# Eight products of zeros instead of three ahead of the second layer's output, and new ones beside the first layer's start and update

## The chip, the cores and the metric

One Trainium2 chip, one core. The kernel is one program on that core, and the metric is the time of one execution on the device in microseconds. The core's engines have their own instruction streams: TensorE (PE) multiplies matrices, VectorE (DVE) and ScalarE (ACT) work on elements, GpSimd (POOL) and SyncE (SP) here mostly start DMA transfers. Engines wait for each other by semaphores, and an engine barrier stands between the blocks of the program. TensorE's clock has two levels, 2.4 GHz and 1.2 GHz; the profile shows which was granted.

## What is computed

Four graph layers over 3125 nodes with 64 features and 53125 edges, each a layer norm, a ReLU and a residual sum around a graph operation. The two that matter here, cut:

```python
# layer 0: two hops of attention over the edges, weighted by relation
h = relu(layernorm(x))
for _ in range(2):
    e = leaky_relu(sum((concat(emb[head], emb[tail]) @ W) * relation[type], -1), 0.2)
    alpha = segment_softmax(e, head)
    emb = segment_sum(emb[tail] * alpha, head) + emb
    emb = emb / max(norm(emb), 1e-12)
    res = 0.5 * res + emb
x = x + res

# layer 1: an edge network, summed by node and turned by one matrix
node_out = segment_sum(edge_v * sqrt(alpha), dst)     # 3125 x 576
x = x + node_out @ W_out                              # 576 x 64
```

## The kernel before

The nodes lie in 25 blocks of 128 (BLOCKS, one node a partition), the edges in 440 steps of 128, sorted by node. Each layer is a row of blocks of code (`nc.Block`), in which every engine has its own function; all engines meet at the end of a block, and the next block begins for all of them together. Inside a block each engine works in the order in which its lines are written; nothing is scheduled by a planner.

Three places of the program are concerned.

Layer 0 begins with the block `l0_start`: SyncE loads weights, TensorE forms two small 64 x 64 products (L464, L465, tile `l0ps_rw`) as soon as two of the loads are there, and VectorE does the layer norm over all 25 blocks (L200 to L208) and copies the result. Then come two hops. A hop begins with the tables (`layer0_tables`, block `l0t0` or `l0t1`): in seven groups, six of four node blocks and one of a single block, TensorE transposes the group (L523, one record for a node block), ScalarE copies the transposes out of PSUM (L539), and TensorE multiplies them by the relation matrices (L529, two records for a node block, as every fp32 product has). A group's products wait for its own copy, and the next group's transposes stand behind the products in TensorE's order, so only one group is under way on TensorE. Logits, a softmax by segments and weighted sums follow, and at the end of the hop the block `l0_update`: VectorE alone divides, adds, normalises and updates (L479 to L495), with one square root on ScalarE. TensorE has no function in that block. The second hop's tables come behind the first hop's update.

The weighted sums (`weighted_sums`) begin with 14 products of zeros on TensorE (L374), which clear the PSUM banks. Products of zeros stand at other places too: 16 at the end of layer 1's loop over the edges (L1782), three in layer 1's output (L1852) and four in layer 3's output (L1151).

Layer 1's output (`layer1_output`) takes the sums by node, `acc`, 128 x 25 x 576 and some columns more. VectorE scales five node blocks at a time (`scaled`: four multiplications of L1825 and one of L1827) and counts the semaphore `s_s`. For every node block TensorE transposes the 576 columns in five pieces (`turn`: four records of L1862, one of L1863), ScalarE copies them to SBUF (L1845, L1846), and TensorE multiplies the five pieces by `W_out` (L1873 and L1874: five products, ten records) into one of two PSUM banks, from which VectorE adds to `x` (L1835). TensorE's order is turn(0), then for each block turn(b+1) and the products of b. turn(0) waits for the load of `W_out` and for VectorE's first `scaled`; ahead of these waits stand the three products of zeros:

```python
for j in range(3):
    T.matmul(ps_t[j % 2][:]..., c.zeros[:, 0:P], c.zeros[:], start=True, stop=True)
pe.wait_ge(s_in, 32)
```

VectorE's order is scaled(0), then for each five blocks scaled of the next five and the five adds.

Layer 3's output (`l3_output`) is built in the same way and isn't changed: products of zeros, then groups of four node blocks with twelve transposes (L1147) and twelve 64-wide products (L1161, 24 records).

Of the kernel before, what the change touches and what calls it, by code (L numbers as in the profile page):

```python
# [15 lines left out]
F32 = mybir.dt.float32  # L16
# [9 lines left out]
N, E, D = 3125, 53125, 64  # L26
P = 128
BLOCKS = -(-N // P)
# [17 lines left out]
BANK = 512  # L46
# [47 lines left out]
def bc(ap, shape):  # L94
    return ap.broadcast_to(shape)
# [38 lines left out]
def program(nc, a, out):  # L134
    with ExitStack() as ctx:
# [56 lines left out]
        for layer in (layer0, layer1, layer2, layer3):  # L192
            layer(nc, c)
            renew()
# [194 lines left out]
def layer0(nc, c):  # L389

    sb, pb, sem, a = c.sb, c.pb, c.sem, c.a
    st = ExitStack()
    full = [P, BLOCKS, D]
    with st:
        G = sb("l0G", [P, STEPS, D], F32, st)
        L = sb("l0L", [P, STEPS, 1], F32, st)
        emb = sb("l0emb", full, F32, st)
        res = sb("l0res", full, F32, st)
        T1 = sb("l0T1", [P, BLOCKS, 3, D], BF16, st)
        K = Scratch(s=sb("l0K1", [D, P], F32, st), w=sb("l0K2", [P, P], F32, st))  # L400
        pick = sb("l0pick", [PARTS, 4, P], BF16, st)
        K3 = sb("l0K3", [P, 5, D], F32, st)
        RW = sb("l0RW", [D, 2 * D], F32, st)
        typ = sb("l0typ", [P, STEPS], F32, st)
        u = sb("l0u", [P, 4, W], F32, st)
        t = Scratch(s=sb("l0s", [P, BLOCKS], F32, st),
                    w=u[:].rearrange("p n f -> p (n f)")[:, 0:BLOCKS * D].rearrange("p (b d) -> p b d", d=D))

        s_w = sem("l0_weights"); s_v = sem("l0_v"); s_q = sem("l0_var"); s_r = sem("l0_root"); s_rw = sem("l0_rw")
        s_k = sem("l0_keys")  # L410
        with ExitStack() as once:
            WT = sb("l0WT", [D, 2 * D], F32, once)
            relT = sb("l0relT", [D, D], F32, once)
            wide = sb("l0K3f", [P, OUTER], F32, once)
            turn = sb("l0turn", [PARTS, 1], I32, once)
            turnF = sb("l0turnF", [PARTS, 1], F32, once)
            ps_rw = pb("l0ps_rw", [D, 2 * D], once)
            block = once.enter_context(nc.Block("l0_start"))

            @block.sync  # L420
            def _(sp):
                sp.dma_start(WT[:], a["l0_WT"]).then_inc(s_w, 16)
                sp.dma_start(relT[:], a["l0_relT"]).then_inc(s_w, 16)
                sp.dma_start(K.s[:, 0:D], a["l1_Wk1"]).then_inc(s_k, 16)
                sp.dma_start(K.s[:, D:P], a["l1_Wv1"]).then_inc(s_k, 16)
                for b in range(2):
                    sp.dma_start(K.w[0:D, b * D:(b + 1) * D], a["l1_Wk2"]).then_inc(s_k, 16)
                    sp.dma_start(wide[b * D:(b + 1) * D, :], a["l1_Wk3"][:, D:F1]).then_inc(s_k, 16)
                    sp.dma_start(K.w[D:P, b * D:(b + 1) * D], a["l1_Wv2"]).then_inc(s_k, 16)
                    sp.dma_start(K3[b * D:(b + 1) * D, 4, :], a["l1_Wk3"][:, 0:D]).then_inc(s_k, 16)  # L430
                sp.wait_ge(s_k, 16 * 10)

            @block.vector
            def _(dve):
                V = nc.vector
                v = Chain(dve, s_v)

                def root(ins):
                    ins.then_inc(s_q, 1)
                    dve.wait_ge(s_r, 1)  # L440
                v.link(V.tensor_copy(turn[:], c.iota_p[0:PARTS, :]))
                v.link(V.tensor_scalar(turn[:], turn[:], 7, None, ALU.bitwise_and))
                v.link(V.tensor_copy(turnF[:], turn[:]))
                v.link(V.tensor_scalar(pick[:].rearrange("p n (b d) -> p (n b) d", b=2),
                                       bc(c.iota[0:PARTS, 0:8].unsqueeze(2), [PARTS, 8, D]), turnF[:, 0:1], None, ALU.is_equal))
                dve.wait_ge(s_k, 16 * 10)
                for b in range(2):
                    v.link(V.tensor_copy(K3[b * D:(b + 1) * D, 0:4, :],
                                         wide[b * D:(b + 1) * D, :].rearrange("p (d c t) -> p t c d", c=4, t=2)[:, b, :, :]))
                v.link(V.tensor_copy(typ[:], c.recS[:, 0:STEPS, 2]))  # L450
                layernorm_relu(v, V, root, c.x, emb, t)
                v.link(V.tensor_copy(res[:], emb[:]))
                dve.wait_ge(s_rw, 1)
                v.link(V.tensor_copy(RW[:], ps_rw[:]))

            @block.scalar
            def _(act):
                act.wait_ge(s_q, 1)
                nc.scalar.activation(t.s[:], t.s[:], ACT.Sqrt).then_inc(s_r, 1)

            @block.tensor
            def _(pe):
                pe.wait_ge(s_w, 32)
                nc.tensor.matmul(ps_rw[:, 0:D], WT[:, 0:D], relT[:], start=True, stop=True)  # L464
                nc.tensor.matmul(ps_rw[:, D:2 * D], WT[:, D:2 * D], relT[:], start=True, stop=True).then_inc(s_rw, 1)  # L465

        for hop in range(2):
            layer0_tables(nc, c, f"l0t{hop}", emb, t.w, T1, RW)
            layer0_logits(nc, c, f"l0a{hop}", G, L, T1, typ, K.s, K.w, K3, pick, u, hop)
            segment_exp(nc, c, f"l0e{hop}", L, c.penS, 1)  # L470
            with nc.psum_tensor(f"l0ps{hop}", [P, 28, P], F32) as ps:
                weighted_sums(nc, c, f"l0s{hop}", "src", G, L, ps, entries=hop)
                s_v = sem(f"l0u{hop}"); s_q = sem(f"l0q{hop}"); s_r = sem(f"l0r{hop}")
                with nc.sbuf_tensor(f"l0agg{hop}", [P, BLOCKS, D + 1], F32) as agg, nc.Block(f"l0_update{hop}") as block:
                    @block.vector
                    def _(dve):
                        V = nc.vector
                        v = Chain(dve, s_v)
                        v.link(V.tensor_copy(agg[:], ps[:, 0:BLOCKS, 0:D + 1]))  # L479
                        den = agg[:, :, D:D + 1]  # L480

                        v.link(V.tensor_scalar(t.s[:].unsqueeze(2), den, 0.0, None, ALU.is_equal))
                        v.link(V.tensor_tensor(t.s[:].unsqueeze(2), den, t.s[:].unsqueeze(2), ALU.add))
                        v.link(V.reciprocal(t.s[:], t.s[:]))
                        v.link(V.tensor_tensor(agg[:, :, 0:D], agg[:, :, 0:D], bc(t.s[:].unsqueeze(2), full), ALU.mult))
                        v.link(V.tensor_tensor(emb[:], emb[:], agg[:, :, 0:D], ALU.add))
                        v.link(V.tensor_tensor(t.w[:], emb[:], emb[:], ALU.mult))
                        v.link(V.tensor_reduce(t.s[:], t.w[:], AX.X, ALU.add))

                        V.tensor_scalar(t.s[:], t.s[:], 1e-30, None, ALU.max).then_inc(s_q, 1)  # L490
                        dve.wait_ge(s_r, 1)
                        v.link(V.tensor_scalar(t.s[:], t.s[:], 1e-12, None, ALU.max))
                        v.link(V.reciprocal(t.s[:], t.s[:]))
                        v.link(V.tensor_tensor(emb[:], emb[:], bc(t.s[:].unsqueeze(2), full), ALU.mult))
                        v.link(V.scalar_tensor_tensor(res[:], res[:], 0.5, emb[:], ALU.mult, ALU.add))  # L495
                        if hop == 1:
                            v.link(V.tensor_tensor(c.x[:], c.x[:], res[:], ALU.add))

                    @block.scalar
                    def _(act):  # L500
                        act.wait_ge(s_q, 1)
                        nc.scalar.activation(t.s[:], t.s[:], ACT.Sqrt).then_inc(s_r, 1)
# [1282 lines left out]
def layer1_output(nc, c, acc):  # L1785

    sb, pb, sem, a = c.sb, c.pb, c.sem, c.a
# [3 lines left out]
    with ExitStack() as st:  # L1791
# [10 lines left out]
        block = st.enter_context(nc.Block(name))  # L1802

        @block.sync
        def _(sp):
            sp.dma_start(Wo[:, 0:4, :], a["l1_W_out"][D:F1, :].rearrange("(c p) o -> p c o", p=P)).then_inc(s_in, 16)
            sp.dma_start(Wo[0:D, 4, :], a["l1_W_out"][0:D, :]).then_inc(s_in, 16)
# [40 lines left out]
        @block.tensor  # L1848
        def _(pe):
            T = nc.tensor  # L1850
            for j in range(3):
                T.matmul(ps_t[j % 2][:].rearrange("p a f -> p (a f)"), c.zeros[:, 0:P], c.zeros[:], start=True, stop=True)  # L1852
            pe.wait_ge(s_in, 32)

# [713 lines left out]
```

## Time and profile before

| what | value |
|---|---|
| median of 3 runs | 4978.8 us |
| the three runs | 4940.62, 4983.69, 4978.8 us |
| the profiled execution | 4974.0 us |
| its span, first to last instruction | 4972.3 us |
| TensorE busy with products | 3460.7 us (70%) |
| VectorE busy | 3053.5 us (61%) |
| GpSimd busy | 2858.6 us (57%) |
| ScalarE busy | 1239.7 us (25%) |
| mean granted clock of TensorE | 0.804 of full |

How to read it: the profile is of one execution. The span is cut into stretches of different make, and the shares above are means over them; what a stage costs is read from that stage. Two views are used below.

The busy time by stretches has in each row the stretch in microseconds from the span's start, its length, then for TensorE's products (PE), its weight loads (PEld), VectorE, ScalarE and GpSimd the busy time and the number of records in brackets, then PEclk, the clock that TensorE was granted as a share of 2.4 GHz (0.50 is 1.2 GHz), and the share and rate of the DMA.

The instructions in order of time have in each row the start, the time from the first start to the last end, the engine, the line, the operation, the tiles as result <- operands, their shapes and the number of records; in square brackets how long the engine stood idle ahead of it and what ended that. A busy time includes the last record's tail, so a run of records is longer than their spacing times their number. PEq is TensorE's sequencer, here at a block's beginning.

### The profile page before, as it was taken

How to read it: one execution, taken by the hardware profiler on the slowest of the kernel's cores; microseconds unless marked ns; L12 is line 12 of the kernel's file. 1: busy time of each engine (PE TensorE's matmuls, PEld its weight loads, DVE VectorE, ACT ScalarE, POOL GpSimd, SP SyncE). 2: the span in 40 equal slices, each digit the busy share in tenths (PEclk: the TensorE clock that was granted, in tenths of full speed). 3: DMA queues.
4: the chain of work that ended last, by engine and by line, in shares of the span. 5: the costliest groups of instructions: out<-in, count | busy, mean ns of one | idle time of the engine just before them, and what ended most of it. 6: DMA issues, size and time to landing. Idle time of an engine off the chain costs nothing. (4 is left out here: it accounts for less than half of the span.)

```text
span 4972.3 us, 96575 instructions
## 1 busy us (share of the span) xinstructions
PE 3460.7 (70%) x19486; PEld 2276.3 (46%) x19487; DVE 3053.5 (61%) x7800; ACT 1239.7 (25%) x4444; POOL 2858.6 (57%) x3304
## 2 busy tenths in 40 slices
PE   3334323999978699997456666599999986656556
PEld 1333322444437344445445555355555572245555
DVE  8777763666657566666633333778777722266665
ACT  0000002223221122231000000488888810011111
POOL 0677741777756377775367676266666600077774
PEclk9999995888879688888755555699999958875887
DMA  1332222677740355551156666122333316422222
GB/s 25 59 58 54 55 55 73 200 203 203 203 87 0 80 131 129 130 127 14 27 157 167 164 163 160 34 72 75 73 72 72 70 43 290 195 53 52 52 51 35
DMA packets 529813, 492.49 MB, mean 99 GB/s; under 512 B 244776, under 2 KB 418630, under 8 KB 524486
## 3 DMA queue, kind: packets, MB, share of 16 engines
q1 hardware_dynamic: 284134, 297.94, 21.1%
q0 software_dynamic: 83712, 87.75, 10.4%
q10 hardware_dynamic: 161888, 105.92, 7.3%
q8 instruction: 28, 0.46, 0.0%
q14 instruction: 51, 0.42, 0.0%
HBM read 350.30 MB, written 140.94 MB: 99 GB/s over the span
## 5 line engine op out<-in xcount | busy, mean ns | idle before, releaser
L1204 POOL DMA_INDIRECT l3aY<-rows,l3src x440 | 425.9, 968 | 514.6 <-POOLq L114 380.9
L1660 ACT ACTIVATE l1vxs<-l1vxa,l1val 128x64 f32<-128x64 f32 x2640 | 649.0, 396 | 131.0 <-POOL l1vxa L1623 131.0
L2011 POOL DMA_INDIRECT recS_dram<-rbuf,idx x416 | 417.5, 1004 | 277.9 <-DVE idx L2184 167.5
L606 POOL DMA_INDIRECT l0a0R<-table,recS x440 | 426.8, 970 | 259.4 <-issue 127.6
L1430 POOL DMA_INDIRECT l1aR<-rows,l1src x440 | 427.1, 971 | 250.7 <-issue 130.5
L606 POOL DMA_INDIRECT l0a1R<-table,recS x440 | 423.3, 962 | 218.1 <-issue 128.5
L1751 PE MATMUL l1vps_s<-l1vY,l1vH 128*128 128x291 f32 x1760 | 492.1, 421 | 3.9 <-DMA l1vH<-l_onehots 3.2
L1305 PE MATMUL l3aps_s<-l3aY,l3aH 128*128 128x193 f32 x880 | 260.2, 461 | 232.0 <-DVE l3aY L1243 232.0
L2260 PE MATMUL ps_sel<-C,HT 128*128 128x25 f32 x832 | 197.8, 391 | 308.7 <-DVE Cc L2153 308.7
L1711 DVE TENSOR_TENSOR l1vY<-l1vps_d,l1vxs 128x576 f32<-128x576 f32 x440 | 313.4, 753 | 132.8 <-POOL l1vxs L1625 78.3
L1751 PEld LDWEIGHTS l1vps_s<-l1vY,l1vH 128*128 128x128 f32 x1760 | 316.2, 189 | 164.3 <-issue 84.8
L1702 DVE TENSOR_TENSOR l1acc<-l1acc,l1vps_s 128x582 f32 x440 | 332.4, 756 | 35.0 <-PE l1vps_s L1751 4.0
L2260 PEld LDWEIGHTS ps_sel<-C,HT 128*128 128x128 f32 x832 | 185.2, 327 | 319.3 <-DVE Cc L2153 319.3
L1305 PEld LDWEIGHTS l3aps_s<-l3aY,l3aH 128*128 128x128 f32 x880 | 214.7, 271 | 244.5 <-DVE l3aH L1269 188.9
L1764 PE MATMUL l1vps_d<-l1V,l1vg 64*128 64x288 f32 x1760 | 274.0, 430 | 52.2 <-DVE l1vY L1711 50.1
L1623 POOL TENSOR_TENSOR l1vxa<-l1vR,l1L 128x72 f32<-128x72 f32 (+1 forms) x440 | 117.2, 295 | 304.3 <-DVE l1vY L1711 171.5
L1509 DVE TENSOR_TENSOR l1az<-l1aps_q,l1aR 128x256 f32<-128x256 f32 x110 | 46.7, 425 | 380.1 <-DMA l1aR<-rows,l1src 231.7
L364 POOL DMA_INDIRECT adj<-recS x220 | 221.4, 1006 | 66.8 <-issue 66.8
L1635 POOL DMA_INDIRECT adj<-l1vent,l1ventI x220 | 216.2, 983 | 62.2 <-issue 44.9
L1558 PE MATMUL l1aps_z<-ident,l1az 128*128 128x128 f32 x220 | 75.6, 447 | 222.9 <-DVE l1az L1509 220.0
L1764 PEld LDWEIGHTS l1vps_d<-l1V,l1vg 64*128 64x128 f32 x1760 | 152.0, 186 | 167.4 <-DVE l1vY L1711 141.1
L1567 PEld LDWEIGHTS l1aps_l<-l1Wl,l1ascT 128*128 128x128 f32 x880 | 196.1, 328 | 31.3 <-DVE l1ascT L1515 31.3
(580 smaller groups left out, 7316.8 us busy)
## 6 DMA issues: line engine op xcount, KB each, us to landing
l2A<-adj SPq DMA_DIRECT2D x39, 1600.0 KB, 14.8
adj<-zeros SPq DMA_DIRECT2D x55, 732.0 KB
l1akk<-keys SPq DMA_DIRECT2D x110, 256.0 KB
l_onehots<-l1aH ACTq DMA_DIRECT2D x110, 256.0 KB
l1vH<-l_onehots SPq DMA_DIRECT2D x110, 256.0 KB, 2.8
row<-in_src_by_tile SPq DMA_DIRECT2D x106, 256.0 KB
l0a0loc<-locS_dram SPq DMA_DIRECT2D x111, 128.0 KB
l0a1loc<-locS_dram SPq DMA_DIRECT2D x111, 128.0 KB
```

The lines of the kernel that those rows point to most:

```text
L364: nc.gpsimd.indirect_dma_start(out=c.adj, out_offset=bass.IndirectOffsetOnAxis(ap=c.recS[:, s, 0:1], axis=0), in_=c.recS[:, s, 3:4].bitcas ...
L606: nc.gpsimd.indirect_dma_start(out=R[y][:, k, :], out_offset=None, in_=c.table, in_offset=bass.IndirectOffsetOnAxis(ap=c.recS[:, g * U + k ...
L1204: nc.gpsimd.indirect_dma_start(out=Y[y][:, k, D:2 * D], out_offset=None, in_=c.rows_flat, in_offset=bass.IndirectOffsetOnAxis(ap=src[:, g ...
L1305: last = T.matmul(ps_s[h][k // 2][:, k % 2, :], H[h][:, k, :], Y[y][:, k, :], start=True, stop=True)
L1430: nc.gpsimd.indirect_dma_start(out=R[h][:, k, :], out_offset=None, in_=c.rows_flat, in_offset=bass.IndirectOffsetOnAxis(ap=src[:, g * U + ...
L1660: last = A_.activation(view[:, s, :], xa[h][:, k, :], ACT.Copy, scale=val[:, ds(at + k, 1), 1 + s:2 + s].rearrange("p a f -> p (a f)"))
L1702: V.tensor_tensor(d, d, ps_s[j], ALU.add).then_inc(s_acc, 1)
L1711: V.tensor_tensor(Y[h][:, k, 0:F1].rearrange("p (t f) -> p t f", t=2), ps_d[k % 2], xs[h][:, k, :].rearrange("p (t f) -> p t f", t=2), ALU ...
L1751: last = T.matmul(ps_s[k % 2][:, j, :], H[h][:, k, :], Y[h][:, k, j * HALF_M:(j + 1) * HALF_M], start=True, stop=True)
L1764: last = T.matmul(ps_d[b][:, j, :], g2[h][b * D:(b + 1) * D, k // 2, :], V3[b * D:(b + 1) * D, j * HALF_F:(j + 1) * HALF_F], start=True, s ...
L2011: last = nc.gpsimd.indirect_dma_start(out=c.recS_dram, out_offset=bass.IndirectOffsetOnAxis(ap=idx[h][:, k:k + 1], axis=0), in_=rbuf[h][:, ...
L2260: last = T.matmul(ps_sel[h][:, k, :], HT[h][:, k * P:(k + 1) * P], C[:, h, k, :], start=True, stop=True)
```

## The change

`l0_start` gets a PSUM bank of its own (`l0ps_z`) and ten products of zeros behind the two small products; `l0_update` gets a bank too and, in the first hop only, a function for TensorE with twelve products of zeros and no wait; layer 1's output gets eight products of zeros instead of three ahead of its waits. Each is 128 x 128 by 128 x 512 in fp32, two records on TensorE. No result is read. No wait and no transfer is added.

```diff
@@ l0_start
+            ps_z = pb("l0ps_z", [P, BANK], once)
...
                 nc.tensor.matmul(ps_rw[:, D:2 * D], WT[:, D:2 * D], relT[:], start=True, stop=True).then_inc(s_rw, 1)
+                for j in range(10):
+                    nc.tensor.matmul(ps_z[:], c.zeros[:, 0:P], c.zeros[:], start=True, stop=True)
@@ l0_update
-                with nc.sbuf_tensor(f"l0agg{hop}", [P, BLOCKS, D + 1], F32) as agg, nc.Block(f"l0_update{hop}") as block:
+                with nc.sbuf_tensor(f"l0agg{hop}", [P, BLOCKS, D + 1], F32) as agg, \
+                        nc.psum_tensor(f"l0ps_z{hop}", [P, BANK], F32) as ps_z, nc.Block(f"l0_update{hop}") as block:
+                    if hop == 0:
+                        @block.tensor
+                        def _(pe):
+                            for j in range(12):
+                                nc.tensor.matmul(ps_z[:], c.zeros[:, 0:P], c.zeros[:], start=True, stop=True)
@@ layer1_output
-            for j in range(3):
+            for j in range(8):
                 T.matmul(ps_t[j % 2][:].rearrange("p a f -> p (a f)"), c.zeros[:, 0:P], c.zeros[:], start=True, stop=True)
             pe.wait_ge(s_in, 32)
```

## Rows read from the trace of the kernel before

**Rows 1.** Busy time by stretches, around layer 1's output
```profile
3968.50:3970.90 2.40, 0.15 (x1) 0.00 (x0) 1.25 (x3) 2.40 (x11) 2.07 (x6) 1.00 1.55 40
...
3984.20:3992.30 8.10, 8.10 (x34) 6.07 (x32) 1.44 (x2) 0.00 (x0) 0.00 (x0) 1.00 0.00 1
...
3995.90:3997.80 1.90, 0.00 (x0) 0.00 (x0) 1.83 (x3) 0.00 (x0) 0.00 (x0) 1.00 0.00 0
3997.90:3999.10 1.20, 0.00 (x0) 0.00 (x0) 1.17 (x3) 0.00 (x0) 0.00 (x0) 0.50 0.00 0
...
4042.90:4086.70 43.80, 43.49 (x188) 39.92 (x186) 6.48 (x18) 8.88 (x24) 0.00 (x0) 0.50 0.00 1
```

**Rows 2.** Instructions in order of time, layer 1's output: beginning, one block, end
```profile
3992.98 2.81 PE L1852 MATMUL l1ops_t<-zeros 128*128 128x512 f32 x6 [0.62 <-PEq L1595]
...
3998.56 0.49 DVE L1827 TENSOR_TENSOR l1acc<-l1acc,l1oz 128x320 f32<-128x320 f32 x1
3998.97 3.40 DVE L1825 TENSOR_TENSOR l1acc<-l1acc,l1oz 128x400 f32<-128x400 f32 x4
...
3999.20 1.09 PE L1862 MATMUL l1ops_t<-ident,l1acc 128*128 128x128 f32 x4 [3.41 <-DVE l1acc L1827]
...
4000.54 0.58 ACT L1845 COPY l1oaT<-l1ops_t 128x512 f32<-128x512 f32 x1 [5.45 <-PE l1ops_u L1863]
...
4001.36 1.94 PE L1873 MATMUL l1ops_o<-l1oWo,l1oaT 128*128 128x64 f32 x8
...
4010.80 1.11 PE L1862 MATMUL l1ops_t<-ident,l1acc 128*128 128x128 f32 x4
...
4014.27 1.12 PE L1862 MATMUL l1ops_t<-ident,l1acc 128*128 128x128 f32 x4
...
4086.43 0.22 DVE L1835 TENSOR_TENSOR x<-x,l1ops_o 128x64 f32<-128x64 f32 x1 [2.29 <-PE l1ops_o L1874]
```

**Rows 3.** Busy time by stretches, in layer 3's output
```profile
4936.60:4956.90 20.30, 20.16 (x162) 17.80 (x161) 12.22 (x24) 7.72 (x15) 0.00 (x0) 1.00 0.10 21
...
4960.50:4963.70 3.20, 3.20 (x29) 2.93 (x28) 0.42 (x1) 0.58 (x3) 0.00 (x0) 1.00 0.00 0
```

**Rows 4.** TensorE's instructions in order of time, one group of layer 3's output
```profile
4944.06 0.62 PE L1147 MATMUL l3wps_t<-ident,l3h 128*64 128x128 f32 x4
...
4945.49 2.89 PE L1161 MATMUL l3wps_m<-l3W,l3weT 64*128 64x64 f32 x24
4948.31 0.30 PE L1147 MATMUL l3wps_t<-ident,l3h 128*64 128x128 f32 x1
```

**Rows 5.** Busy time by stretches, from the two small products to the first tables
```profile
787.10:807.40 20.30, 0.69 (x4) 0.50 (x4) 13.07 (x13) 0.23 (x1) 0.00 (x0) 0.50 0.08 19
```

**Rows 6.** Instructions in order of time, first transposes of the first hop's tables
```profile
808.25 1.03 PE L523 MATMUL l0t0ps_t<-ident,l0emb 128*64 128x128 f32 x4 [20.43 <-PEq L411]
```

**Rows 7.** Instructions in order of time, first hop's weighted sums: 24 records of zeros
```profile
1453.60 12.88 PE L374 MATMUL l0ps<-zeros 128*128 128x512 f32 x24 [1.65 <-PEq L228]
```

**Rows 8.** Busy time by stretches, beside these zeros
```profile
1455.00:1458.20 3.20, 3.20 (x5) 1.22 (x4) 3.20 (x8) 0.00 (x0) 2.59 (x3) 0.50 0.01 0
1458.40:1462.00 3.60, 3.60 (x9) 1.52 (x8) 0.14 (x1) 0.00 (x0) 2.69 (x4) 1.00 0.01 0
```

**Rows 9.** Busy time by stretches, behind the first hop's weighted sums
```profile
1608.50:1611.80 3.30, 0.00 (x0) 0.00 (x0) 0.00 (x0) 0.00 (x0) 0.00 (x0) 1.00 0.00 0
1612.00:1618.20 6.20, 0.00 (x0) 0.00 (x0) 0.00 (x0) 0.00 (x0) 0.00 (x0) 0.50 0.00 0
```

**Rows 10.** Instructions in order of time, first update and the second hop's tables
```profile
1618.28 1.85 DVE L479 COPY l0agg<-l0ps 128x1625 f32<-128x1625 f32 x1 [15.35 <-PEq L331]
...
1631.29 1.82 DVE L495 SCALAR_TENSOR_TENSOR l0res<-l0res,l0emb 128x1600 f32<-128x1600 f32 x1
1633.65 1.03 PE L523 MATMUL l0t1ps_t<-ident,l0emb 128*64 128x128 f32 x4 [25.38 <-PEq L474]
...
1637.36 1.06 PE L523 MATMUL l0t1ps_t<-ident,l0emb 128*64 128x128 f32 x4
```

## The prediction

> **What bounds the kernel now.** The page's chain of the end is of no use here: it holds the last microseconds only. So I read the three places of the change by stretches. The granted clock of a stretch is PEclk: 1.00 is 2.4 GHz, 0.50 is 1.2 GHz.
>
> The large one is the second layer's output. TensorE leaves the edge loop at 1.00 and runs three products of zeros, six records in 2.81 us. It then stands still from 3995.8 to 3999.2, because the first transpose waits for VectorE's first scaling, which ends at 3998.56 + 0.49 = 3999.05 [rows 1, 2]. The clock still reads 1.00 up to 3997.8 and 0.50 from 3997.9. It never comes back, although TensorE is busy 43.49 of the last 43.80 us: this stage is bound by TensorE, at half clock. One block of 128 nodes is 15 records (five transposes, ten records of the five fp32 products, two each) and takes 4014.27 - 4010.80 = 3.47 us [rows 2]; 25 blocks are 87 us. VectorE and ScalarE wait for it.
>
> The same kind of work stands once in this trace at full clock. Layer 3's output, transposes and 64-wide products too, starts behind products of zeros without a pause, and holds 1.00 for 20.3 us [rows 3]. There twelve transposes take 4945.49 - 4944.06 = 1.43 us and 24 product records 4948.31 - 4945.49 = 2.82 us [rows 4]: 0.12 us a record, where layer 1's output pays 3.47 / 15 = 0.23.
>
> The two other places are bound by VectorE: TensorE stands still for 20.43 us ahead of the first hop's tables and for 25.38 us ahead of the second's, VectorE works through both, and the clock is at 0.50 before they begin [rows 5, 6, 9, 10].
>
> **The change part by part.** Nothing is removed or moved; no semaphore and no DMA is added. It adds TensorE records: two for each product of zeros.
>
> *Eight products instead of three ahead of layer 1's output.* Sixteen records at full clock, 0.43 us each (six in 2.81 with the last one's tail), take 6.9 us from 3992.98, to about 3999.9. The first transpose could start at 3999.20 [rows 2], so it comes 0.7 us late, and there is no pause. Then, if the clock holds, a block costs 15 x 0.118 = 1.77, and 1.80 with the change from 128 to 64 rows: 25 x (3.47 - 1.80) = 41.8 us back. From this I take three things. The late start is 0.7. At the beginning, two turns take 1.1 us at full clock, to 4001.0; ScalarE needs 4001.36 - 4000.54 = 0.82 us for a block's two copies [rows 2] and is then the one waited for, until about 4001.5: 0.5. And VectorE scales the next five blocks in 3.40 + 0.49 = 3.9 us [rows 2] ahead of its adds, and two output banks hold TensorE for it: with 1.8 us a block TensorE has some 3.6 us of work before it needs the add, so four times 0.3, 1.2 us. VectorE in all (five scalings, 25 adds of 0.22 us [rows 2]) has 25 us and is no bound. Sum: 41.8 - 0.7 - 0.5 - 1.2 = **39.4 us**; the stage would end near 4047 instead of 4086.65. What comes next (a barrier, then the load of the matrix) starts earlier by that, and nothing of it ran beside this stage. From below: if the clock is lost at once, nothing is gained and 0.7 lost. From above: all of 41.8.
>
> *Twelve products in the first update.* The weighted sums begin their own zeros at half clock too: 24 records took 12.88 us there, 0.50 in the stretch to 1458.2 and 1.00 from 1458.4 [rows 7, 8]. Twelve products are just 24 records: from 1618.25 they end near 1631.1. VectorE's last step ends at 1631.29 + 1.82 = 1633.11 and the tables start at 1633.65 [rows 10]: hidden by 2 us, cost nothing. Without that cover, all 24 at half clock (0.86 each), they would end at 1638.8 and cost 5. A pause of 2.5 us is left. Pauses here were survived at 2.4 us (3968.5 to 3970.9) and for 3.3 us (from 1608.5 to 1611.8), and lost at some 2.1 us (3995.8 to 3997.9) [rows 1, 9], so it is about even whether the tables begin at 1.00. Will it hold there? A group takes 1637.36 - 1633.65 = 3.71 us [rows 10] with 12 records; at full clock each gives back 0.11 us as above, 1.35 us a group, some 8.5 for all six and a quarter. But its turns, one ScalarE copy and its products stand one behind the other, without a second group in flight, so TensorE waits in each group, where layer 3's output was busy all of its 20.3 us. I expect it to lose the clock after a group or so: **1 us**, between 0 and 8.5.
>
> *Ten products in the first layer's start.* They follow the two small products, behind which TensorE now stands still for 20.43 us, from 787.8 to the tables at 808.25 [rows 6]. 20 records are four fewer than 24: 12.88 - 4 x 0.43 = 11.2 us, an end at 799.0, so they are hidden. That leaves a pause of 9.2 us ahead of the tables. The clock was gone within 3.7 us at both pauses above [rows 1, 9], so the tables begin at 0.50 as before: **0 us**. If it could be held, 8.5.
>
> VectorE beside zeros: no row of the update itself; TensorE writes a bank of its own. I take 0.
>
> **A rule against it.** In layer 3's output the clock stood at 1.00 through twelve transposes and 24 narrow products a group, for 20.3 us, and it was at 1.00 again from 4960.5 [rows 3, 4]. The Trainium skill ("TensorE: Matmul & The Clock Gate", Part 4: PE-mode transpose) says that transposes don't count as TensorE work in the same way and don't bring the full clock. By that rule, with a third of each block transposes, layer 1's output would fall back soon; by the rows it keeps the clock. The trace doesn't bear the rule out for these fp32 transposes.
>
> **The rivals.** (1) *Layer 1's output loses the clock anyway*, at the start or at one of VectorE's stalls. For it: the clock, once at 0.50, didn't return in that stage for 87 us of steady work. Against it: layer 3's output, whose products use 64 rows where these use 128, so this work is denser. If it goes within the first 3 us, these give back some 3, less 0.7: with the update's 1, 4971. Chance 0.10. (2) *The tables keep the clock.* For it: 64-row products and transposes as in layer 3's output. Against it: the waits in every group. One of the two stages holding gives 7.5 more: 4974 - 39.4 - 8.5 = 4926. Chance 0.09. (3) *Slower: the zeros themselves run at half clock.* If TensorE is at 0.50 at 3993 and in the update and doesn't rise, 16 records take 13.8 us and 24 take 20.6: 7.6 and 5 us later, 4987, and no gain. It decides only if the clock falls before 3993; against it stand 1.00 from 3984.2 to 3992.3 [rows 1] and the rise within 5 us [rows 7, 8]. Chance 0.02. (4) *Part of the change does nothing*: so I hold of the ten products at the start; it is in the forecast.
>
> **How the numbers follow.** The profiled execution took 4974.0 us (span 4972.3 and 1.7 around it): 4974.0 - 39.4 - 1 - 0 = 4933.6. It lies 4.8 below the median of the runs, 4978.8; from that the sum gives 4938.4. I predict **4937**. The three runs are 4940.62, 4978.8 and 4983.69: the first is 38 us lower. A run in which the old pause of 3.4 us happened not to drop the clock would be lower by 41.8 less 1.7, 40. That fits, and pauses do differ in what they drop; but no trace of that run is here, so it is a hint only, that holding the clock is worth this much. It would also mean that the change takes a gain that some runs had already.
>
> The forecast has 0.79, with its own range of 4927 to 4947 (stage 37 to 41 us, tables 0 to 4, median or profiled execution as the base). With (2) at 0.09 just at the lower end, 4925 to 4950 leaves out (1), (3) and little else: under 2 in 10. One per cent, which is about what a measurement here can tell from no change, is 50 us. Faster by over 1% needs 4929 from the median, so rival (2) and a low base: 0.08. Within 1%: 0.91, forecast and rival (1) together. Slower by over 1%: 0.01, since (3) gives no more than 0.3%.
>
> **What would show it.** Right, if PEclk of the stretch from 3999.9 to the end of layer 1's output is 1.00, a block takes 1.8 us and ScalarE or VectorE shows up as releaser of TensorE there; if the update's 24 records take near 12.9 us and end before VectorE does; if the tables of the first hop stand at 0.50, 3.7 us a group; and if nearly all of the gain lies between 3993 and 4087. Wrong, if the clock falls to 0.50 in the middle of layer 1's output, if both tables run at 1.00, or if the zeros reach past VectorE's last step.

## The result and the profile after

| | before | changed |
|---|---|---|
| median | 4980.17 us (19 runs) | 4943.18 us (19 runs) |
| lowest and highest | 4936.57 to 4998.76 | 4936.71 to 4954.77 |
| mean | 4971.5 | 4944.3 |
| the profiled execution, its span | 4974.0, 4972.3 | 4942.01, 4940.3 |

The ratio is 0.994, with a 95% interval of 0.9919 to 0.996: faster, by some 0.6%, well under one per cent and yet clear of no change. Two things of this table matter later. The runs of the kernel before lie in two groups, 7 of 19 near 4944 us and 12 near 4987, with nothing between 4952.44 and 4978.8; the changed kernel has one group, near 4944. So the gain is 37 us in the median, but only 27 in the mean: part of what the change gives, some runs had already.

Layer 1's output in the changed kernel, by stretches (columns as in [rows 1]):

```profile
4001.00:4007.90 6.90, 6.87 (x16) 3.11 (x17) 6.20 (x12) 0.29 (x1) 0.00 (x0) 1.00 0.09 21
4008.00:4011.00 3.00, 2.71 (x22) 2.31 (x21) 2.86 (x4) 1.39 (x4) 0.00 (x0) 1.00 0.00 0
4011.00:4030.00 19.00, 19.00 (x150) 17.55 (x150) 7.22 (x18) 7.40 (x20) 0.00 (x0) 1.00 0.00 1
4030.00:4050.00 20.00, 20.00 (x159) 18.41 (x158) 7.98 (x19) 7.40 (x20) 0.00 (x0) 1.00 0.00 1
4050.00:4056.80 6.80, 6.39 (x50) 5.78 (x49) 0.88 (x4) 2.22 (x6) 0.00 (x0) 1.00 0.01 4
```

PEclk is 1.00 from the first product of zeros to the last block, where [rows 1] had 0.50 from 3997.9 on. TensorE has no idle time from 4011 to 4050, and had hardly any before, but the same records now take little more than half the time. The instructions of that place in order of time (columns as in [rows 2]; the lines of this function stand ten higher than before):

```profile
4001.03 7.11 PE L1862 MATMUL l1ops_t<-zeros 128*128 128x512 f32 x16 [0.30 <-PEq L1605]
...
4006.63 0.49 DVE L1837 TENSOR_TENSOR l1acc<-l1acc,l1oz 128x320 f32<-128x320 f32 x1
...
4007.97 0.60 PE L1872 MATMUL l1ops_t<-ident,l1acc 128*128 128x128 f32 x4
...
4009.51 1.10 PE L1883 MATMUL l1ops_o<-l1oWo,l1oaT 128*128 128x64 f32 x8 [0.28 <-ACT l1oaT L1856]
...
4010.91 0.66 PE L1872 MATMUL l1ops_t<-ident,l1acc 128*128 128x128 f32 x4
...
4012.81 0.66 PE L1872 MATMUL l1ops_t<-ident,l1acc 128*128 128x128 f32 x4
```

The first transposes have no bracket: they follow the zeros without a pause. VectorE's first scaling ended at 4006.63 + 0.49 = 4007.12, so they come 4007.97 - 4007.12 = 0.85 us after they could. [Rows 2] had 0.15 there (3999.20 against 3999.05): 0.7 late, as forecast. The one wait of TensorE behind them is 0.28 us for ScalarE. A block takes 4012.81 - 4010.91 = 1.90 us, where it took 3.47. From the first zeros to the end of the last product the stage takes 55.36 us; before it was 93.42. **38.06 us** come from here.

The two places in layer 0, by stretches, in the order start, its pause, first tables, then update (two), its pause, second tables:

```profile
787.00:799.00 12.00, 10.58 (x20) 4.16 (x18) 6.45 (x7) 0.00 (x0) 0.00 (x0) 0.83 0.11 30
799.00:808.00 9.00, 1.03 (x4) 0.54 (x4) 7.99 (x9) 0.23 (x1) 0.00 (x0) 0.64 0.00 1
808.20:832.50 24.30, 18.55 (x71) 13.96 (x71) 7.10 (x16) 3.54 (x7) 0.00 (x0) 0.50 0.00 1
...
1622.30:1627.40 5.10, 5.10 (x6) 2.02 (x7) 4.93 (x6) 1.11 (x1) 0.00 (x0) 0.50 0.00 0
1627.60:1635.30 7.70, 7.70 (x19) 3.08 (x17) 7.20 (x8) 0.23 (x1) 0.00 (x0) 1.00 0.00 0
1635.40:1637.50 2.10, 0.00 (x0) 0.00 (x1) 1.60 (x1) 0.00 (x0) 0.00 (x0) 1.00 0.00 0
1637.80:1670.00 32.20, 19.17 (x75) 14.13 (x72) 14.38 (x19) 3.73 (x7) 0.00 (x0) 0.50 0.18 51
```

At the start the zeros bring 1.00, and it is lost in the pause behind them. In the update the zeros begin at 0.50 and end at 1.00, as [rows 8] did; 1.00 outlasts the pause of some 2 us and is gone at 1637.70, just behind the beginning of the tables. Those two instructions:

```profile
1622.16 13.17 PE L483 MATMUL l0ps_z<-zeros 128*128 128x512 f32 x24 [8.72 <-PEq L331]
1635.17 1.82 DVE L505 SCALAR_TENSOR_TENSOR l0res<-l0res,l0emb 128x1600 f32<-128x1600 f32 x1
1637.53 0.90 PE L533 MATMUL l0t1ps_t<-ident,l0emb 128*64 128x128 f32 x4 [2.20 <-PEq L478]
```

From the first transposes to the last product, TensorE takes 23.93 us in the first tables and 23.80 in the second, 23.94 in both before. The tables gave 0.1 us in this profile.

The two profiled executions differ by 32.0 us of span, not by 38.2. The rest was lost where nothing was changed: from the first transposes of the first hop's tables to the zeros of its weighted sums it is 1458.19 - 806.95 = 651.2 us, and was 1453.60 - 808.25 = 645.4 in [rows 6, 7]. A stage between them, all logits and softmax, takes some us more or less from one execution to the next, and a single pair of profiles can't tell a change of 1 us.

### The profile page after: what moved, and what is told of

It is laid out like the page before. It is cut to its first block and busy times, and to the rows that moved or that the text cites. A ratio compares the mean times of both kernels' runs of the same rounds, so it can differ in the third digit from the quotient of the medians.

```text
span 4940.3 us, 96683 instructions
## 1 busy us (share of the span) xinstructions
PE 3451.8 (70%) x19540; PEld 2251.9 (46%) x19541; DVE 3051.2 (62%) x7800; ACT 1239.2 (25%) x4444; POOL 2857.4 (58%) x3304
```

## The experiments

The theory (A in the expectations): the gain is layer 1's output alone, and there only because TensorE has no pause ahead of its transposes, so that the clock stays at 1.00; the tables give about 1 us or nothing. The rivals: the gain, or some of it, comes from layer 0; what counts is chance, runs of before being high or low in any case; and the tables lose the clock for another reason than their pauses.

### Each part alone

Eight zeros in layer 1's output only, in the kernel before:

```diff
-            for j in range(3):
+            for j in range(8):
```

> The kernel before with eight products of zeros instead of three ahead of layer 1's output, and nothing in layer 0. Theory A (the whole gain is the clock kept through layer 1's output): clock 1.00 from the zeros to the end of that stage, the stage 55.6 us long as in the changed kernel, every run between 4936 and 4955, median 4944. Theory B (layer 0's products give a part of the gain): some 1 to 8 us slower than the changed kernel, 4945 to 4951.

Measured: 4937.22 us, beside 4972.3 for the kernel before on that chip; ratio 0.9937 (0.9915 to 0.9958), that of the whole change. The stage takes 55.37 us of TensorE, as in the changed kernel. And the rest alone (the changed kernel with three zeros again in layer 1's output):

> The changed kernel with three products of zeros ahead of layer 1's output, as before: only layer 0's parts. Theory A: no different from the kernel before, its runs in the same two groups, near 4944 and near 4987; both tables at 0.50, some 24.3 us each but for a first part of the second. Theory B: both groups 1 to 8 us lower.

Measured: 4968.19, ratio 0.9986 (0.9956 to 1.0017). Layer 1's output is at 0.50 and takes 93.38 us. The second tables took 22.46 us, 1.5 less than before, since here the clock fell a little later; the first ones 23.93. Sorted by group, its runs have means of 4934.3 and 4971.8 us, those of the kernel before 4933.7 and 4973.0. So the theory holds for both: the gain is layer 1's output, and layer 0's part, a microsecond or so, can't be told from none in the time.

### How much of a pause

No zeros at all there, and six instead of eight:

> The kernel before without any product of zeros ahead of layer 1's output, so TensorE stands still for some 6.8 us instead of 3.4. Theory A (the two groups of the kernel before are runs in which that pause did or did not cost the clock): the clock is lost in every run, one group of runs at 4979 to 4999, none under 4970. Rival (the two groups come from another stage): some four runs in ten near 4944 as before.

> The kernel before with six products of zeros: they end some 0.9 us ahead of the first transpose, so a short pause stays and the first transpose isn't late. Theory A: clock 1.00 through the stage in every run, the stage 54.9 us, 0.7 less than with eight, runs 4936 to 4954. Rival (TensorE must not stand still at all): two groups as in the kernel before, near 4944 and 4987.

None: 4971.66, ratio 1.0006 (0.9975 to 1.0037). The median is as expected, but 2 of its 12 runs came at 4933.4 and 4937.8, in the lower group, where none was expected: with a pause of 6.5 us no run should keep the clock. The idea in the prediction, that the low runs are those in which the pause of 3.4 us didn't drop it, doesn't explain them. Six: 4932.69, ratio 0.9935 (0.9912 to 0.9957), one group. Its stage is 0.7 us shorter than with eight (54.68), as expected, and it kept 1.00 across a pause of 0.84 us.

### What the two groups are

A profile shows one execution, so the stage was put 36 times behind itself in one program. Each copy stands behind a barrier and a block of 14 to 18 products of zeros, which bring 1.00, writes to a spare tile, and has 0, 3 or 4 zeros in turn:

```diff
+        for r in range(36):
+            c.renew()
+            with nc.psum_tensor(f"warm{r}", [P, BANK], F32) as ps_w, nc.Block(f"l1_warm{r}") as block:
...
+                    for j in range(14 + r % 5):
+                        nc.tensor.matmul(ps_w[:], c.zeros[:, 0:P], c.zeros[:], start=True, stop=True)
+            layer1_output(nc, c, acc, f"r{r}o", (0, 3, 4)[r % 3], sink=True)
...
-            for j in range(3):
+            for j in range(zeros):
```

> The kernel before, with layer 1's output repeated 36 times behind the first (the sums go to a spare tile; the time of the whole is about 3.5 ms longer), each time behind a block of 14 to 18 products of zeros that brings TensorE to full clock, and with 0, 3 or 4 products of zeros in turn, 12 times each. Eight products alone made one group of runs; but two of twelve runs with none at all were in the low group as well. Theory A (a pause costs the clock in some executions only, the more the longer it is, and in a few the dense first two turns bring it back): with none, all 12 begin at 0.50 and 0 to 4 end at 1.00; with three 2 to 6 of 12 are at 1.00 through the stage, some 55 us; with four 4 to 9; the others take 93 us, and no stage lies between but for one that changes on its way. Rival (the low group comes from elsewhere): all 12 with three alike, all 12 with none alike.

The time of a copy, from its first transposes to its last product, takes one of two values, about 49.5 or 86 to 87 us: 37 to 38 us apart. The means of the two groups of runs lie 43, 39 and 37 us apart in the three sets of runs of the kernel before that have both. Two copies without zeros, the first and the fourth; their first instructions are alike:

```profile
4064.41 1.09 PE L1872 MATMUL r0ops_t<-ident,l1acc 128*128 128x128 f32 x4 [6.53 <-DVE l1acc L1837]
...
4360.70 1.09 PE L1872 MATMUL r3ops_t<-ident,l1acc 128*128 128x128 f32 x4 [6.53 <-DVE l1acc L1837]
```

By stretches, the beginning and the rest of the first one, and then the whole of the fourth:

```profile
4064.50:4067.70 3.20, 3.20 (x16) 2.95 (x16) 3.06 (x5) 1.48 (x4) 0.00 (x0) 0.50 0.00 0
4067.90:4110.00 42.10, 42.10 (x332) 38.77 (x331) 15.64 (x38) 15.99 (x43) 0.00 (x0) 1.00 0.00 1
4360.70:4447.00 86.30, 86.30 (x373) 79.53 (x373) 19.71 (x44) 18.51 (x50) 0.00 (x0) 0.50 0.00 1
```

The first copy begins at 0.50 too. Its clock comes back 3.4 us after its first transposes, behind ten transposes (two turns) and the first six product records, and then stays. The fourth is as busy and never gets it back. With three zeros, one copy that lost the clock for good and one that got it back:

```profile
4803.60:4805.00 1.40, 1.18 (x10) 0.91 (x10) 1.33 (x3) 0.73 (x3) 0.00 (x0) 1.00 0.00 0
4805.20:4890.00 84.80, 84.80 (x365) 78.08 (x365) 18.07 (x42) 17.48 (x48) 0.00 (x0) 0.50 0.00 1
5101.00:5102.00 1.00, 1.00 (x7) 1.00 (x6) 0.97 (x2) 0.44 (x2) 0.00 (x0) 0.50 0.00 0
5102.20:5148.00 45.80, 45.80 (x358) 42.11 (x357) 15.88 (x39) 17.02 (x46) 0.00 (x0) 1.00 0.01 1
```

All 36 copies, and those of the second program of this kind below (the pause is the idle time that the trace puts ahead of the first transposes; the expectations give it rounded or with the records' tails taken otherwise):

| zeros ahead | pause, us | lost the clock | of these, got it back early | us, kept or got back | us, lost |
|---|---|---|---|---|---|
| 0 | 6.53 | 12 of 12 | 3 | 49.6 | 87.2 |
| 3 (as before) | 3.4 (3.79 in one) | 12 of 12 | 3 | 49.5 to 49.6 | 86.3 to 87.2 |
| 4 | 2.56 | 12 of 12 | 0 | none | 86.2 to 87.2 |
| 5 | 1.70 | 1 of 12 | 0 | 48.4 to 48.5 | 86.2 |
| 6 | 0.84 (1.22 in one) | 1 of 12, the one with 1.22 | 0 | 48.4 to 48.5 | 86.2 |
| 0, and three behind the first turn | 6.53 (6.82 in one) | 12 of 12 | 12 | 52.0 to 53.1 | none |

So the pause of the kernel before costs the clock every time, and the fast copies are those in which the first two turns and products brought it back: 3 of 12 with three zeros. The 4 to 9 fast copies expected with four zeros didn't come. In the kernel before the lower group has 20 of 84 runs in all (7 of 19, 6 of 35, 0 of 7 and 7 of 23, in four sets). None of these 20 was profiled, but the program with the copies also runs the stage itself ahead of them, unrepeated, with three zeros and behind its own edge loop, and there it is of the fast kind, 55.85 us from the first zeros where the kernel before has 93.42. By stretches, its beginning and its rest:

```profile
3992.80:3996.00 3.20, 3.20 (x17) 2.95 (x15) 3.06 (x5) 1.48 (x4) 0.00 (x0) 0.50 0.02 5
3996.20:4042.00 45.80, 45.80 (x359) 42.14 (x358) 15.95 (x40) 17.02 (x46) 0.00 (x0) 1.00 0.00 1
```

So the lower group is explained by runs in which the clock came back at the stage's beginning, and so are the two low runs without zeros (2 of 12, against 3 of 12 copies).

Which copies got it back goes with the moment at which the clock fell. With three zeros it came back in the three copies where it fell between 0.26 us ahead of the first transposes and 0.17 behind them, and in none of the nine where it fell 1.02 us ahead or 0.34 to 1.95 behind. Without zeros it came back in the three where it fell 3.37 to 3.53 us ahead, and in none of the nine with 1.17 to 2.96 or 3.84 ahead. With four zeros no fall lay between 0.41 ahead and 0.34 behind. The unrepeated stages with three zeros agree: 0.13 behind, it came back (the stage just shown); 0.31 behind (the second program below), 1.37 ahead (the kernel before) and 0.98 ahead (layer 0's part alone), it didn't. The moment differs from copy to copy, and no run set it on purpose.

What remained was the rival that it is all chance. The second program has five and six zeros, and, in the third kind of copy, none ahead but three behind the first block's transposes, so that the dense work at the beginning lasts longer:

```diff
-            layer1_output(nc, c, acc, f"r{r}o", (0, 3, 4)[r % 3], sink=True)
+            layer1_output(nc, c, acc, f"r{r}o", (5, 6, 0)[r % 3], sink=True, late=(0, 0, 3)[r % 3])
...
             turn(0)
+            for j in range(late):
+                T.matmul(ps_z[:], c.zeros[:, 0:P], c.zeros[:], start=True, stop=True)
```

> The repeated stage again, 36 times, now with 5 products of zeros, with 6, and with none but three products behind the first block's transposes, 12 times each. In the first repetition the clock was lost in every one of the 24 pauses of 2.7 and 3.5 us; the fast stages (3 of 12 with none, 3 of 12 with three, 0 of 12 with four) were those in which it came back 3.2 to 3.6 us behind the first transposes. Theory A1 (what decides is whether TensorE's first microseconds of the stage bring the clock back): with three products behind the first transposes it comes back in 12 of 12, late by some 6 us, the stage some 54 us from the first transposes; with five (pause 1.8 us) and six (0.9 us) it is never lost and all 24 take some 49 us. Rival (the clock comes back by chance): one stage in four at full clock with the three late products; with five some still lost.

By stretches: a copy with five zeros that kept the clock, one with five that lost it (two rows), and one with three late ones (two rows):

```profile
4383.20:4431.00 47.80, 47.52 (x373) 43.65 (x373) 19.25 (x44) 18.40 (x50) 0.00 (x0) 1.00 0.00 1
5685.80:5687.80 2.00, 1.72 (x14) 1.45 (x15) 1.93 (x3) 1.25 (x4) 0.00 (x0) 1.00 0.00 0
5687.90:5771.50 83.60, 83.60 (x361) 76.95 (x361) 17.64 (x42) 17.05 (x47) 0.00 (x0) 0.50 0.00 1
4308.00:4312.00 4.00, 4.00 (x8) 1.88 (x7) 2.83 (x4) 0.74 (x2) 0.00 (x0) 0.50 0.02 4
4312.40:4360.00 47.60, 47.60 (x372) 43.62 (x370) 15.87 (x39) 17.76 (x48) 0.00 (x0) 1.00 0.00 1
```

With three late products all 12 get the clock back, 3.2 to 5.4 us after the first transposes, where two turns and the first products alone did it in 3 of 12. The late products fill no wait: in the first copy above, without them, TensorE is busy for all of the 3.20 us at the beginning too. They make the first stretch of dense work longer, by six records of 128x512. So what stands at the beginning has its part in whether the clock comes back, and the rival that all is chance falls. That a copy's later work, as busy as it is, never brought it back in 84 us stays unexplained. The stretch that did has ten transposes and six product records, and a later block five and ten; no run tests whether that is why. A short pause is no full safety either, where none of the 24 copies was expected to lose the clock: one in twelve lost it at 1.70 us, and one at 1.22. In both it fell 2.0 to 2.1 us behind the first transposes, and one copy each can't tell whether the pause's length or its moment was the reason. Eight zeros leave no pause.

### The tables

The rival on the tables was that they can't hold the clock at all. First, in the changed kernel, with zeros that reach up to them, then with one product of zeros in each group too, between its transposes and its wait for ScalarE's copy:

```diff
-                for j in range(10):
+                for j in range(20):
...
-                            for j in range(12):
+                            for j in range(14):
```

> The changed kernel with twenty instead of ten products in the first layer's start and fourteen instead of twelve in the first update, so that the zeros end within about one microsecond of the tables' first transposes. It tests whether the tables keep a clock that they are given. Theory A (they lose it after a group or so, since TensorE waits in each group): the first group or two of each table at 1.00, then 0.50; each table 22 to 23 us instead of 24.3, some 3 us off the changed kernel in all. Theory B (they keep it): each table some 16 us, 17 us off in all.

```diff
+                nc.tensor.matmul(ps_z[:, 0:256], c.zeros[:, 0:P], c.zeros[:, 0:256], start=True, stop=True)
                 pe.wait_ge(s_c, j + 1)
```

> The same, and in each group of the tables one more product of zeros, 256 wide (0.43 us at full clock), between the transposes and the wait for ScalarE's copy, where TensorE waits 0.67 us at half clock. Theory A (it is the waits that lose the clock): both tables at 1.00 to the end, 1.3 us less a group, some 16 us a table, 17 us off the changed kernel. If the filling delays the products: 0.1 to 0.3 us a group less. Rival (64-row work can't hold the clock): tables at 0.50 after a group or two, 24 us and up.

Reaching only, by stretches, first tables:

```profile
804.90:814.00 9.10, 6.43 (x46) 4.99 (x47) 4.33 (x7) 2.32 (x4) 0.00 (x0) 1.00 0.01 3
814.10:823.60 9.50, 7.81 (x31) 5.52 (x29) 2.55 (x6) 1.42 (x3) 0.00 (x0) 0.50 0.00 0
```

They begin at 1.00, hold it for nine us, nearly four groups, and lose it: 18.75 us instead of 23.94. The second ones, behind a pause of 1.11 us where the first had 0.30, lost it at 1629.86, 2.3 us after they began: 22.59. That is 6.5 us in both tables, where some 3 were expected. The wait in each group, first group of the first tables:

```profile
806.14 1.16 PE L539 MATMUL l0t0ps_m<-l0RW,l0t0eT 64*128 64x128 f32 x8 [0.67 <-ACT l0t0eT L549]
```

Filled, by stretches, first and second tables, and two groups in order of time:

```profile
805.80:821.30 15.50, 14.00 (x89) 10.38 (x89) 6.92 (x13) 3.73 (x7) 0.00 (x0) 1.00 0.01 2
1624.10:1639.50 15.40, 13.99 (x89) 10.36 (x89) 6.92 (x13) 3.73 (x7) 0.00 (x0) 1.00 0.01 2
```

```profile
805.85 0.60 PE L534 MATMUL l0t0ps_t<-ident,l0emb 128*64 128x128 f32 x4 [1.41 <-PEq L411]
806.28 0.60 PE L536 MATMUL l0t0ps_z<-zeros 128*128 128x256 f32 x2
807.11 1.16 PE L541 MATMUL l0t0ps_m<-l0RW,l0t0eT 64*128 64x128 f32 x8 [0.23 <-ACT l0t0eT L551]
808.20 0.63 PE L534 MATMUL l0t0ps_t<-ident,l0emb 128*64 128x128 f32 x4
```

Both tables hold 1.00 to the end: 15.41 us each, 8.5 less than before, the size that the prediction gave for holding it. The two records of zeros fit into TensorE's wait for ScalarE, of which 0.23 us is left; without them it is 0.67. So the rival that the tables can't hold the clock falls. How the product of zeros does it isn't separated here: it shortens the wait, and it also puts 128-row work among work of 64 rows.

The times, with the kernel before at 4972.66: 4928.06 for reaching, ratio 0.9913 (0.9897 to 0.993), and 4927.62 for filling, 0.9906 (0.9889 to 0.9922). Each has four runs, and the kernel before seven there, none of them in the lower group. Filling should have been 10 us below reaching (3.3 and 7.2 in the tables) and was not. In its profile layer 3's output takes 50.0 us, against 38.7: an unchanged stage that lost the clock at 4881.21, 8.5 us after its beginning and 1.1 us behind a wait for VectorE:

```profile
4880.10 0.62 PE L1159 MATMUL l3wps_t<-ident,l3acc 128*64 128x128 f32 x4 [1.92 <-DVE l3acc L1125]
```

In the thirteen profiles it took 36.3 to 50.0 us. This accounts for the profiled run; what the other three runs of filling lost, no profile shows.

### Both together

Filled tables, and six zeros in layer 1's output:

> The same filled tables, with six instead of eight products ahead of layer 1's output: 0.7 us less there. Theory A: 18 us off the changed kernel and some 1.1% off the kernel before over both of its groups of runs. Rival: no better than six products alone, whose ratio to before was 0.9935.

Measured: 4917.6, ratio 0.9891 (0.9875 to 0.9908). Because of the lost 10 us above, both it and the changed kernel were measured again, side by side:

> The changed kernel once more, beside the next one on one chip: 0.9935 of the kernel before, runs in one group.

> Filled tables and six products ahead of layer 1's output, beside the changed kernel on one chip: 17.7 us less than that (8.5 for each of the two tables, 0.7 for layer 1's output), 0.990 of the kernel before. Rival (some of it given back behind the tables): 10 us or less.

The changed kernel again: 4952.45, ratio 0.9952 (0.9925 to 0.9978) to a kernel before at 4988.06. The combined one: 4935.34, ratio 0.992 (0.9895 to 0.9944), 17.1 us below the changed one; 2 x 8.5 + 0.7 = 17.7 was expected. It beats both kernels.

## Why the prediction was right or wrong

**The forecast case came.** Layer 1's output holds 1.00, the gain lies there, both tables stay at 0.50 but for a moment, and the time lies in the likeliest case's own range. Rivals 1 to 3 did not occur: eight profiles with six or eight zeros there all have the short stage, no table kept the clock without more than the change does, and no block of zeros ran at half clock to its end.

**The step that failed is the last one: "One per cent, which is about what a measurement here can tell from no change, is 50 us."** The three runs shown spread over 43 us, and I took that for the measurement's width. It was not: 38 of these 43 us lie between the one run of the lower group and the two of the upper, and within a group the 19 runs lie within 16 and 20 us. With 19 runs the ratio is known to 0.2%, and the interval of 0.9919 to 0.996 lies wholly below 1. A gain that I had put at 41.8 us of 4978.8, 0.84%, was therefore to be called faster, and it went into "within 1%" with 0.91, as not to be told from no change, instead. The hint had both groups in its hands (one run 38 us low, of the right size) and should have been carried into this step: where a run of before already lies at the forecast, the spread can be the effect itself and not noise.

**The hint's mechanism was wrong.** "A run in which the old pause of 3.4 us happened not to drop the clock": it dropped it in 12 of 12 copies with three zeros. By the copies and the unrepeated stage, the low runs are those that got it back at the stage's beginning. Its consequence was right, that the change takes a gain that some runs had already: 27 us in the mean against 37 in the median.

**The base.** 4937 lies between the profiled execution's 4933.6 and the median's 4938.4. The larger set's median less the measured terms is 4980.2 - 38.1 - 0.1 = 4942.0; 4943.2 was measured. Of the 6.2 us that I was low, 1.3 are layer 1's output, 0.9 the tables and 2.8 the base (4937 and the forecast terms make 4977.4, and 4980.2 was measured); 1.2 stay open. That the sum comes so near is in part luck: the median of before is one of the lowest of its upper group, whose mean is 4987.5. From that mean the changed runs lie 43 us away, 5 more than the measured terms, and no run shows where these come from.

**The terms.**

| term | forecast, us | measured, us |
|---|---|---|
| a block at full clock | 1.80 | 1.90 |
| 25 blocks | 41.8 back | 39.3 back |
| late start | 0.7 | 0.7 |
| ScalarE at the beginning | 0.5 | 0.28 |
| VectorE's stalls | 1.2 | at most 0.35 (three blocks of 2.01 to 2.02) |
| layer 1's output | 39.4 back | 38.1 back |
| update's zeros | 12.88, hidden by 2 | 13.17, hidden by 1.7 |
| second tables | 1 (0 to 8.5) | 0.1; 1.4 and 1.5 in two other profiles |
| first tables | 0 | 0 |
| VectorE beside the zeros | 0 | 0 (1622.16 to 1636.99, as long as 1618.28 to 1633.11) |

The block was mis-sized because I took its records at the 0.118 of layer 3's output; here they are 1.90 / 15 = 0.127. VectorE's stalls were over-counted: three blocks took 0.11 to 0.12 us longer than the others, and the trace shows no wait of TensorE for VectorE behind the first transposes.

**The tables' bound.** "I expect it to lose the clock after a group or so", for the wait in each group, came in the second tables, which lost it 0.2 to 2.5 us after they began, in the changed kernel and with zeros reaching up to them; with the wait filled by a product of zeros, the 8.5 us are there. For the first tables the reason given, a pause of 9.2 us, was only half of it; without the pause they held for four groups.

**The comparison with layer 3's output.** It was weaker than the prediction put it. Between the two stretches of [rows 3] the same trace has this one:

```profile
4957.00:4960.30 3.30, 3.30 (x16) 2.59 (x15) 1.22 (x5) 1.74 (x3) 0.00 (x0) 0.50 0.19 40
```

TensorE is busy for all of it and was for 20.16 of the 20.30 us at 1.00 before it, and yet the clock is at 0.50. So that work loses the clock without a pause too, and the rows could not show that layer 1's output would hold it. The eight profiles show that.

**The rule against it.** The prediction took from the Trainium skill ("TensorE: Matmul & The Clock Gate", Part 4: PE-mode transpose) that layer 1's output would fall back soon, since transposes don't count in the same way and don't bring the full clock. That didn't come: a third of a block's records are transposes, and all eight profiles with six or eight zeros hold 1.00 through 25 blocks. The stretch ahead of the clock's return in the first copy has ten transposes among its sixteen records. What transposes alone would do, no run shows.

## What to carry to other kernels

Where a stage bound by TensorE stands at half clock although it is busy throughout, look at the pause ahead of it: filling that pause costs nothing as long as the filling ends before the awaited operand comes (six products here; eight came 0.7 us late), and one product of zeros placed in a short wait inside each group can hold the clock where the work alone doesn't. Sort the runs before quoting a spread: two groups with nothing between them can be two states of one stage, and their distance then tells about what a change there can give. Judge small gains by the stage in the trace, and by enough runs for the interval, not by one pair of profiled executions.

## What the runs showed of the hardware

- One moment decides for a whole stage. With the same instructions a stage takes 49.6 or 87.2 us, by whether the clock came back 3.2 to 3.6 us behind its first transposes; otherwise, busy 86.3 of 86.3 us, it stays at 0.50.
- In the copies the outcome goes with when the clock fell: with three zeros it came back only where the fall lay between 0.26 us ahead of the first transposes and 0.17 behind them (3 of 3, against 0 of 9).
- Between a pause that always cost the clock (2.56 us, 12 of 12) and one that hardly did (1.70, 1 of 12) lies less than a microsecond. The fall comes at no fixed point of the program: with three zeros between 1.0 us ahead of the first transposes and 1.95 behind them, so TensorE may already be at work again when it comes.
- Layer 3's output, with 64-row products, does not hold the clock surely: in each of the thirteen profiles the clock fell at least once within it. In the kernel before it fell after 20.3 us at 1.00, with TensorE busy 20.16 of them; in the profile of filling it fell 8.5 us after the stage began, behind a wait of 1.92 us for VectorE. The stage takes 36.3 to 50.0 us. Layer 1's output, with 128-row ones, held it in each of eight profiles with six or eight zeros ahead. Why the two differ was not tried.
